# Local attention of layer 2: the output projection waits for the last pass but one of the transpose ring

## The diff under test

The wait of the `y` pass inside the turns is for one copy less; the last ones, behind the last turn (`i is None`), wait as before.

```diff
                         at, which = passed(i, more, what)
-                        eng.wait_ge(passed_copied, at)
+                        eng.wait_ge(passed_copied, at if i is None else at - 1)
                         out = pT[which]
                         for c in range(4):
                             ins = eng.matmul(out[:, 0:P], oT[k % 2][:, c, :], wo[:, c, :], start=(c == 0), stop=(c == 3))
```

## The program it belongs to

```python
WINDOW, HEADS, DIM_HEAD = 64, 8, 64
q, k, v = split(shift_token(x) @ wqkv, 3)      # each split into 8 heads of 64
q, k = l2norm(q) * qs, l2norm(k) * ksc
q, k = rotary_xpos(q, k)
# every window of 64 queries looks at its own and the preceding 64 keys, causal
sim  = where(mask, -max, (q * 8) @ k.T)
o    = softmax(sim) @ v
x    = x + concat_heads(o) @ wo                # the output projection, 512 -> 128
```

## The kernel as it stood

| what | value |
|---|---|
| time, median of 3 runs | 8801.11 us (8798.95 to 8804.32) |
| profiled execution: time, and its span | 8805.56 us, 8803.5 us |
| stage l2t0, 5690 to 6620 us: PE, DVE, ACT, POOL busy | 812.08, 644.75, 502.89, 411.57 of 930 us |
| stage l2t1, 6820 to 7720 us: PE, DVE, ACT, POOL busy | 793.23, 596.63, 496.24, 347.63 of 900 us |
| granted TensorE clock in these two stretches | 0.98, 0.99 |
| DVE waited for scores (L2627 behind PE L2731), 5690 to 6620 us | 95.0 us in 63 waits, longest 4.5 us |

### One profiled run, no edit

One profiled execution on the slowest core, in us unless ns is written; L12 is line 12 of the kernel. 1 busy time (PEld: TensorE's weight loads), 2 busy tenths in 40 slices (PEclk: granted clock), 3 DMA queues, 4 the chain that ended last, 5 costly groups with the idle time before them and its releaser, 6 DMA issues. The chain is left out here.

```text
span 8803.5 us, 153538 instructions
## 1 busy us (share of the span) xinstructions
PE 7819.7 (89%) x53946; PEld 5546.0 (63%) x53946; DVE 6584.6 (75%) x13236; ACT 5613.6 (64%) x10019; POOL 1519.1 (17%) x1289
## 2 busy tenths in 40 slices
PE   7888887999997888888889998688888888889998
PEld 6777666666674444444467776466666666666667
DVE  8999998777557999999954445777765666676777
ACT  7888887888346877777834443355553555527886
POOL 0000000000220000000001111244431434310002
PEclk9999998999998999999989999899999999999999
DMA  1000000000000222222220000000000000000000
GB/s 50 0 0 0 0 0 1 0 0 0 0 0 26 79 79 82 79 79 79 84 75 0 0 0 16 0 0 0 0 0 5 0 0 0 0 0 1 0 0 20
DMA packets 54723, 166.53 MB, mean 19 GB/s; under 512 B 7666, under 2 KB 31936, under 8 KB 37824
## 3 DMA queue, kind: packets, MB, share of 16 engines
q1 hardware_dynamic: 54592, 164.79, 5.2%
HBM read 156.36 MB, written 8.42 MB: 19 GB/s over the span
## 5 line engine op out<-in xcount | busy, mean ns | idle before, releaser
L965 ACT ACTIVATE l1f_hT<-l1f_pH,l1f_b 128x512 f32<-128x512 f32 x512 | 351.8, 687 | 543.0 <-PE l1f_pH L902 534.7
L469 DVE TENSOR_TENSOR_SCAN l0a_state<-l0a_decay,l0a_drive 128x1024 f32<-128x1024 f32 x256 | 584.4, 2283 | 40.5 <-ACT l0a_decay L697 40.5
L2686 POOL TENSOR_TENSOR l2t_inv<-l2t_n,minus_half 128x16 f32<-128x16 f32 x128 | 419.9, 3280 | 1032.9 <-DVE l2t_n L2585 1032.7
L1965 PEld LDWEIGHTS l1a_p<-l1a_prod,ident 128*128 128x128 f32 x4096 | 480.9, 196 | 166.7 <-DVE l1a_prod L1840 117.4
L1965 PE MATMUL l1a_p<-l1a_prod,ident 128*128 128x128 f32 x4096 | 498.6, 282 | 78.4 <-DVE l1a_prod L1840 74.0
L582 PE MATMUL l0a_pY<-l0a_prod,ident 128*128 128x256 f32 x2048 | 537.1, 410 | 0.1
L688 ACT ACTIVATE l0a_dta<-l0a_dt,l0a_a_floor,l0a_a_half 128x255 f32<-128x255 f32 x1024 | 528.0, 589 | 0.8
L910 PEld LDWEIGHTS l1f_pY<-shared,l1f_hT 128*128 128x128 f32 x4096 | 472.7, 192 | 39.2 <-issue 39.2
L831 DVE SCALAR_TENSOR_TENSOR l1f_r<-l1f_pY,l1f_gates,l1f_r 128x128 f32<-128x128 f32 x512 | 144.2, 344 | 450.8 <-PE l1f_pY L910 450.8
L910 PE MATMUL l1f_pY<-shared,l1f_hT 128*128 128x128 f32 x4096 | 476.7, 275 | 0.0
L902 PE MATMUL l1f_pH<-l1f_xT,shared 128*128 128x512 f32 x1024 | 460.7, 596 | 0.0
(11 more groups left out here) (493 smaller groups left out, 20486.7 us busy)
## 6 DMA issues: line engine op xcount, KB each, us to landing
l1a_window<-val_rows SPq DMA_DIRECT2D x128, 1024.0 KB, 4.6
val_rows<-l1a_val SPq DMA_DIRECT2D x32, 128.0 KB, 1.9
shared<-L_ffn_W SPq DMA_DIRECT2D x1, 2048.0 KB, 8.0
out<-rows SPq DMA_DIRECT2D x1, 2048.0 KB, 8.7
out<-rows SPq DMA_DIRECT2D x1, 1280.0 KB, 6.0
l0a_w_conv<-L_attn_conv_w SPq DMA_DIRECT2D x1, 1024.0 KB, 5.4
l0a_pick<-bc_pick SPq DMA_DIRECT2D x1, 1024.0 KB, 7.5
shared<-L_ffn_w SPq DMA_DIRECT2D x1, 1024.0 KB, 7.0
```

The source lines that it names most:

```text
L469: chain.link(eng.tensor_tensor_scan(out=state[k][:, :, :].rearrange("p g s -> p (g s)"), data0=decay[k][:, :, :].rearrange("p g s -> p (g ...
L965: eng.activation(hT[e % 2][:, c, :], pH[k % 4][:, :], ACT.Gelu, bias=b1[:, k:k + 1] if has_bias else 0.0).then_inc(h_ready, 1)
L1965: ins = eng.matmul(p4[:, t * P:(t + 1) * P], core.ident[:, :], prod[k][:, j, :], start=(k == 0 and j == 0), stop=(k == 1 and j == RUN - 1))
L2686: eng.tensor_tensor(inv[t][:, :], n2[t][:, :], core.minus_half[:, 0:2 * H], ALU.pow).then_inc(inv_ready, 1)
```

## A guess before measuring

The prediction took TensorE to bound the two local attention stages. Its terms, 64 x 0.48 + 58 x 0.8 = 77 us less 2 us given back, made 8801 - 75 = 8726 us, range 8710 to 8755 in 8 of 10 cases.

## On the chip

Faster: a run takes 0.54% less time than it did.

| | before | after |
|---|---|---|
| median time | 8801.49 us (4 runs) | 8751.39 us (4 runs, 8748.14 to 8755.69) |
| ratio after to before | | 0.9946, 95% interval 0.9933 to 0.9958 (the two medians alone give 0.9943) |
| profiled execution: time, span | 8805.56, 8803.5 us | 8755.69, 8753.6 us |

The kernel became faster by 50 us. The time lies inside the range of 8710 to 8755 us, near its upper end, and the gain is 25 us short of the 75 us forecast.

What follows compares the result with a forecast made beforehand.

Steps and rivals of the forecast that it cites:

- What bounds the stages: Two local attention stages: TensorE sets the pace, matmuls busy 812 of 930 and 793 of 900 us; VectorE next, 645 and 597.
- the projections behind the transposed rows: Output projections following the rows' pass: nearly all of each 0.83 us wait goes, 58 x 0.8 us in the sum.
- What the projection waits for afterwards: Output projection: waits for the pass but one in front, the copy of k behind rows, of q behind k.
- the 0.48 us behind k: Output projections following k's pass: start near 6018.6 instead of 6019.07, saving about 0.48 us each, 64 times.
- 2 us for all that is given back: Deduction from the 77 us summed on TensorE's path, leaving a gain of 75 us.
- the reductions of the scores: VectorE starts some no earlier, being busy, but its 95 us per stage of waiting for scores takes this up.
- A slowdown by a lower granted clock: TensorE in these stages: clock 0.92 instead of 0.98, matmuls about 100 us longer, some 8825 us; slower by over 0.2%: 0.03.
- a third of the gain: Called likelier than the clock case: this share turns into waits for exponentials or VectorE, 8750 us; no separate chance given.

## Afterwards

### Why the prediction was right in direction and its gain half too large

**What bounds the stages: right.** The prediction took TensorE as the engine that sets the pace in the two local attention stages, and took each wait removed from it as time won. For the projections behind the transposed rows this held. With the shorter wait only at these the kernel took 8750.05 us against 8797.68 us before, a ratio of 0.9946 (0.9931 to 0.9962). From one half of a turn to the next it was 28.22 us before and is 27.43 us then, so one of these projections wins 0.79 us; there are 29 in a stage, and 2 x 29 x 0.79 = 46 us accounts for nearly all of the 48 us.

**What the projection waits for afterwards: right.** Behind the rows it was to start with the copy of k, near the end of the rows' transposes: it starts 0.48 us after these begin, instead of 1.27 us. Behind k it was to keep 0.3 us of its 0.78: it kept 0.29 us.

**That the 0.48 us behind k reach the end: wrong.** The prediction counted 64 x 0.48 = 31 us for the projections behind k, and 2 us for all that is given back. With the shorter wait only at these projections the kernel took 8795.97 us against 8797.68, a ratio of 0.9998 (0.9989 to 1.0007), and the half turn stayed at 28.21 us: the term is zero as far as can be measured, and 10 us at most. The step that failed was following VectorE only for the reductions of the scores, and not for the division of the attention output. TensorE may not write the next half's output into the accumulators before VectorE has divided the preceding one out of them. VectorE reaches this division behind its work on q and k (sums of squares, products with sine and cosine). That work waits for squares that ScalarE computes ahead of the projection, so it does not start earlier when the projection does. The division ends 4.63 us after the start of this work before the change and 4.62 us after it with the change. So the division ends when it did, and the matmuls that weigh v wait: none shown before, 0.52 us each after, 15.5 us in 30 waits in a stage. In both kernels they go on 0.07 to 0.08 us after the division's end.

**The main cause of the outcome** is thus that one kind of projection, that behind the rows, brings the whole gain (48 us when changed alone, 50 us in the whole change), while the other, that behind k, only moves its wait a few steps further down TensorE's queue, to VectorE's division. The direct proof is the order of VectorE: with the division ahead of the work on q and k, and nothing else altered, the changed kernel took 8706.79 us instead of 8751.39 us, 45 us less (41 us with each set against the kernel before measured with it). That is more than the 31 us counted for the projections behind k, because the division had been 0.26 us late in each half turn already before the change.

**The other ways out that were named.** A slowdown by a lower granted clock was named; the clock did not fall, it is 0.98 and 0.99 in the two stages in both kernels. Likelier than that, it was said, a third of the gain would turn into waits for exponentials or for VectorE, at 8750 us. Of the two it was VectorE alone: TensorE's waits for the exponentials are 25.5 us in 91 waits of a stage in both kernels. That 8750 us came so near to the measured 8751.39 us is in part luck, as the third was worked out from no wait, and so is it that the range, reaching up to 8755 us, held the result. The trace of the kernel before showed the wait that would take it. The division ended at 6021.88 us and the weight load behind it went on at 6021.95 us, 0.07 us later. Where the producer does not move, such a wait gives back all that is won in front of it.

**Why no wait stood there before.** The matmuls' waits of the kernel before name no wait in front of the weighing, yet with the earlier division alone that kernel took 8778.61 us instead of 8797.68, ratio 0.9978 (0.9969 to 0.9987). The weight load of the weighing had come 0.59 us after the start of the transposes in front of it and now comes 0.33 us after; only the weight loads showed it, idle for 0.23 us each and put down to "issue", 14.5 us in 62 waits of both stages, and 0.5 us in 2 waits with the earlier division. The Trainium skill, in "Perfetto Trace Analysis", section "Tensor Engine Instruction (MATMUL, LD_WEIGHTS)", says that a TensorE instruction's end in the profile is estimated rather than observed, and that the queues of VectorE and ScalarE are strictly first in, first out. The traces agree with both: the transposes are shown as busy for 0.60 us in both kernels, whether the first matmul of the weighing starts 0.62 us after them or 0.43. And with the old order VectorE stood idle for 4.57 us in front of its work on q and k, until 6017.25 us, without running the division, though the matmuls whose output the division reads end at 6014.07 us; it ran early only once it was issued early.

### What to carry to other kernels

When a wait of the pacing engine is shortened, follow that engine to its next waits for every other engine, and ask of each whether what it waits for moves along with it; a producer whose own start hangs on something else gives the gain back, here all of it. Look for a release by comparing the end of the last user of the buffer with the start of the next writer (here 0.07 us in both kernels), and not only in the list of waits. An operation that frees a buffer of the pacing engine belongs ahead of longer work that nobody waits for yet: here that order was worth 19 us alone and 41 to 45 us on top of the change.

### What the runs showed of the hardware that was not expected

A wait of TensorE for another engine can stand in the profile as "issue", or in no matmul's wait at all. The 0.52 us in front of the weighing carried the name "issue" and went away with VectorE's order, and 0.26 us in the kernel before stood in front of a matmul with no wait shown, while its weight load showed 0.23 us of "issue". Distances between starts (2.88, 3.37 and 2.62 us from the projection to the weight load of the weighing in the kernel before, the changed one, and the changed one with the earlier division) measured both.
